# One stage for the third feed-forward and the last query projection, and products without a reader at the seams

## The chip, the cores and the metric

The kernel runs on one core of a Trainium2 chip. The core has five engines that run side by side and meet by semaphores: TensorE (PE in the profile: matrix products and transposes, results to PSUM), VectorE (DVE), ScalarE (ACT), GpSimd (POOL), and SyncE (SP), which issues the loads and stores. PSUM has eight banks of 128 x 512 f32. The metric is the device time of one execution in microseconds; the median of three runs is given. TensorE's clock has two levels, 1.2 and 2.4 GHz; the profile gives the granted clock of a stretch as a share of the upper one, so that 0.50 is the lower level.

## The reference

The input `x` is 32 sequences of 128 tokens with 128 features (4096 tokens), the context has the same shape. Four layers follow one another; each is a cross-attention of 16 heads of 8 on the layer-normed tokens, and a feed-forward with experts, both added to `x`:

```
for layer in range(4):
    x = x + attention[layer](layernorm(x), ctx, ctx)   # 0: causal; 2: mask input; 3: rotary q and k
    x = x + feed_forward[layer](layernorm(x))
```

The part that is rebuilt is the end of layer 2 and the start of layer 3. The feed-forward of layer 2 changes only the first 256 of the 4096 tokens (2 of the 32 tiles): eight experts, each a gated pair of products 128 x 256 and a down product, weighted by given routing weights:

```
gate = min(h @ Wg[e] + bg[e], 7);  up = clip(h @ Wu[e] + bu[e], -7, 7)
y = ((up + 1) * gate * sigmoid(1.702 * gate)) @ Wd[e] + bd[e]
x[tokens 0..255] += weight[token, e] * y
```

Layer 3 then needs the queries of all 4096 tokens, rotated: `q = (xn @ Wq + bq) * cos + rotate_half(xn @ Wq + bq) * sin`.

## The kernel before

All of `x` stays in SBUF as 32 tiles of 128 tokens (`x_sb`), in eight groups of four tiles (512 tokens). The work is a chain of blocks, one function each; inside a block every engine runs its own written-out program, and all engines meet at a barrier at the block's end. Nothing is scheduled: the order on an engine is the order in the code, and semaphores hold an instruction until its inputs are there. The blocks of a layer are `project` (queries), `attend` (attention), and the feed-forward: `route` and `gated_mlp` in layer 0; `route`, `places` and `routed_gelu` in layer 1; `ffn2` in layer 2; `route`, `dispatch` and the experts in layer 3. After layers 0 to 2 a small block clears the semaphores. Keys and values of the context are computed ahead, beside other blocks (`context_tensor`, `context_scalar`, `context_vector`).

`project` normalises a group of tokens, transposes it on TensorE (L354, four tiles), copies it from PSUM on ScalarE (L327) and multiplies it by the query weights (L361: one product of 512 columns). In layer 3 there is a second product with swapped weights (L363), and VectorE turns the queries in three steps (`turn`, L218 and L220, and the sum at L287). At the end VectorE spreads the first group of keys and of queries over the heads (`kbd` and `qbd`, L276), which the first scores need. In layer 0 it also converts the masks there, beside a small product for a bias (L368).

`attend` is a software pipeline over the 32 tiles. TensorE computes the scores of four heads at a time on 32 rows (L418), VectorE takes their maxima (L531), TensorE turns the maxima (L495), and only then the transposed scores (L427), ScalarE's exponentials (L573) and the products with the values (L471) begin. With three score banks, the first tiles go at the pace of a score, its mask products (L432 in layer 0, L434 in layer 2) and its maximum. At the end the pipeline drains over the rounds `i` = 34 to 37: normalised heads (`a_an`, L558), a transpose (L503), the output product (L521), the sum into `x_sb` (L543) and its statistics (L545).

`ffn2` transposes its two tiles, waits for all its weights, and runs eight experts on TensorE (L1452, L1461) with VectorE doing all sums and clips (L1506 to L1534) and ScalarE the sigmoid (L1476). It leaves new means and variances of the two tiles (L1543). The last projection begins after the block's end and the clearing of semaphores, with layer norm of all tiles (L84 to L94).

`route` transposes tokens (L921) and multiplies by the router's weights (L929); in layers 0 and 1 two groups of context products stand ahead of the first transposes on TensorE. `routed_gelu` computes the rotated keys of layer 3 (eight groups of context products), waits until they are kept, and then goes through its 48 blocks of 128 tokens: transpose (L1303), four products (L1311), gelu (L1342), four down products (L1321).

## Time and profile before

| | |
|---|---|
| median of three runs | 1443.85 us (1441.04 to 1448.38) |
| the profiled execution | 1446.9 us, of which its span 1445.1 us |
| busy in the span | TensorE 83%, VectorE 60%, ScalarE 46%, GpSimd 33% |
| feed-forward of layer 2, from the end of the attention to the last sum | 970.2 to 1005.0 us |
| last projection, from layer norm to the first scores | 1005.9 to 1036.8 us |
| first scores of the four attentions | 45.48, 382.95, 754.21 and 1036.80 us |

All positions are microseconds from the start of the span. Busy time of TensorE is that of matmuls whose ends are modelled, so that it says little about how well the engine is used. In a row of the timeline, the brackets give the time for which the engine was idle before the row and what ended that; "x4" counts instructions, and a product of f32 counts as two. The row's duration is from its first start to its last end, so neighbouring rows overlap by the depth of the pipeline.

### The profile page before, as it was taken

Reading aid. Unit: us, or ns where it says so; the run is one execution under the profiler, and the core shown is the slowest. Engines: PE = TensorE matmul, PEld = TensorE weight load, DVE = VectorE, ACT = ScalarE, POOL = GpSimd, SP = SyncE. Lnnn points to the kernel's source line nnn. Section 1 sums busy time; section 2 is a strip of 40 time slices with the busy share of each in tenths; the row PEclk is TensorE's granted clock in tenths of the full one; section 3 lists DMA queues with packets and bytes.
Section 4 is the critical chain, followed back from the end, with each engine's and each line's share of the span. In section 5 each row is a group of like instructions: output and inputs, shape, how many; then the busy total and the mean of one; then the engine's idle time right before and its main releaser. Section 6 shows DMA issues by size and latency. Waiting matters only on the chain. (4 is left out here: it accounts for less than half of the span.)

```text
span 1445.1 us, 36710 instructions
## 1 busy us (share of the span) xinstructions
PE 1195.3 (83%) x13655; PEld 797.0 (55%) x13663; DVE 870.0 (60%) x2226; ACT 661.3 (46%) x1633; POOL 476.2 (33%) x965
## 2 busy tenths in 40 slices
PE   6999997999899987899549999974799985496640
PEld 4566665566466655599525566543366655254430
DVE  4577756555678865633454555546778865783335
ACT  4355655222466664266433444442366666252210
POOL 0345511000255510624223343300155510177860
PEclk9799998999899999899868999987799995696555
DMA  6000002900000012123100000000000002503337
GB/s 195 1 3 3 3 3 64 289 10 1 1 3 2 3 41 93 52 84 95 54 13 1 3 2 3 2 22 39 0 3 2 2 2 71 204 31 53 53 40 290
DMA packets 70666, 66.43 MB, mean 46 GB/s; under 512 B 10656, under 2 KB 63968, under 8 KB 69728
## 3 DMA queue, kind: packets, MB, share of 16 engines
q1 hardware_dynamic: 62304, 54.67, 11.6%
q0 software_dynamic: 8192, 9.45, 3.4%
q8 instruction: 112, 1.84, 0.5%
q14 instruction: 58, 0.48, 0.1%
HBM read 39.65 MB, written 24.43 MB: 44 GB/s over the span
## 5 line engine op out<-in xcount | busy, mean ns | idle before, releaser
L531 DVE TENSOR_REDUCE a_m<-psum 128x4 f32<-128x512 f32 x512 | 329.6, 686 | 196.6 <-PE psum L434 88.5
L573 ACT ACTIVATE a_pt<-psum 128x512 f32<-128x512 f32 x512 | 294.2, 600 | 265.7 <-PE psum L462 265.7
L418 PE MATMUL psum<-h_kbd,v_sb 32*128 32x512 f32 x1024 | 318.3, 672 | 14.2 <-PEq L249 11.4
L427 PE MATMUL psum<-h_qbd,k_T 32*128 32x512 f32 x768 | 229.7, 653 | 0.0
L471 PE MATMUL psum<-a_pt,v_x 128*32 128x128 f32 x4096 | 138.4, 276 | 1.0 <-ACT a_at L601 1.0
L618 POOL CAST max_parts<-a_m 128x16 bf16<-128x16 f32 x128 | 25.3, 198 | 338.2 <-DVE a_m L531 338.2
L462 PEld LDWEIGHTS psum<-a_mt,minus_sb 32*128 32x128 bf16 x2048 | 85.8, 94 | 84.3 <-issue 69.5
L418 PEld LDWEIGHTS psum<-h_kbd,v_sb 32*128 32x128 f32 x1024 | 90.6, 191 | 65.2 <-issue 37.0
L471 PEld LDWEIGHTS psum<-a_pt,v_x 128*32 128x32 f32 x4096 | 104.0, 109 | 14.6 <-issue 1.6
L462 PE MATMUL psum<-a_mt,minus_sb 32*128 32x128 bf16 x2048 | 108.6, 216 | 0.0
L642 POOL TENSOR_SCALAR h_kbd<-k_T,head_of 128x512 f32<-128x512 f32 x84 | 57.3, 696 | 133.5 <-SPq L403 133.5
L434 PE MATMUL psum<-mask_sb,ident_rows 32*128 32x512 bf16 x1024 | 80.1, 382 | 0.0
L642 POOL TENSOR_SCALAR h_qbd<-v_sb,head_of 128x512 f32<-128x512 f32 x112 | 76.4, 695 | 0.0
L427 PE MATMUL psum<-h_qbd,ctx_T 32*128 32x512 f32 x256 | 76.2, 652 | 0.0
L190 PE MATMUL psum<-ctx_T,w_attn 128*128 128x512 f32 x64 | 43.6, 770 | 33.5 <-PEq L1133 9.2
L1342 ACT ACTIVATE e_h<-psum,e_w 128x128 f32<-128x128 f32 x192 | 54.9, 368 | 30.4 <-PE psum L1311 30.4
L427 PEld LDWEIGHTS psum<-h_qbd,k_T 32*128 32x128 f32 x768 | 64.7, 186 | 2.2 <-issue 1.2
L434 PEld LDWEIGHTS psum<-mask_sb,ident_rows 32*128 32x128 bf16 x1024 | 35.1, 94 | 50.1 <-issue 36.7
L595 ACT ACTIVATE a_mt<-psum 128x128 bf16<-128x128 bf16 x128 | 34.7, 271 | 54.3 <-PE psum L495 54.2
L1773 DVE TENSOR_SCALAR x_ys<-psum,x_rows 64x128 f32<-64x128 f32 x64 | 22.4, 350 | 57.5 <-DMA sum_rows<-x_ys,w_sumidx 40.3
L1270 POOL DMA_INDIRECT v_sb<-slots_y,w_slot x32 | 30.9, 964 | 74.6 <-DMA slots_y<-e_y 65.4
L1691 POOL DMA_INDIRECT sum_rows<-x_ys,w_sumidx x32 | 50.8, 1588 | 12.6 <-issue 7.9
(282 smaller groups left out, 2461.9 us busy)
## 6 DMA issues: line engine op xcount, KB each, us to landing
sum_rows<-zero_row SPq DMA_DIRECT2D x1, 8448.0 KB, 37.3
end_sums<-sum_rows SPq DMA_DIRECT2D x16, 512.0 KB, 8.3
w_up<-in_f_up SPq DMA_DIRECT2D x1, 4096.0 KB, 17.6
slots_x<-zero_row SPq DMA_DIRECT2D x2, 1536.0 KB, 9.9
e_xb<-slots_x SPq DMA_DIRECT2D x48, 64.0 KB
slots_y<-e_y SPq DMA_DIRECT2D x48, 64.0 KB
w_w<-in_f_w SPq DMA_DIRECT2D x1, 2064.0 KB, 8.9
ctx_T<-in_ctxT SPq DMA_DIRECT2D x4, 512.0 KB, 6.0
```

The lines of the kernel that those rows point to most:

```text
L190: last = nc.tensor.matmul(k_bank, s.wk, src, start=True, stop=True)
L418: return nc.tensor.matmul(score_bank[job % 3], c.qT[r, tokens(t)], c.kbd[r, t // GT % 2, :, within(t)], start=True, stop=not masked)
L427: nc.tensor.matmul(turned_bank[job % 3], c.keys[layer][r, tokens(t)], c.qbd[r, t // GT % 2, :, within(t)], start=True, stop=False)
L434: return nc.tensor.matmul(bank, c.ident_rows[r, s, :], c.mask[r, side, s].rearrange("p h k -> p (h k)"), start=False, stop=stop)
L462: last = nc.tensor.matmul(turned_bank[(4 * st + n) % 3][:, j * P:(j + 1) * P], c.minus[r, j, :], mt[r, st % 2, :], start=False, stop=j == 3)
L471: last = nc.tensor.matmul(pv[32 * g:32 * g + 32, f, :], c.vx[:, t % 2, h, :], pt[:, t % 2, h, :], start=odd == 0, stop=odd == 1)
L531: nc.vector.reduce_max(m[:, t % 2, 4 * r:4 * r + 4], score_bank[job % 3].rearrange("p (h k) -> p h k", h=4), AX).then_inc(maxed, 1)
L573: nc.scalar.activation(pt[:, t % 2, 4 * r:4 * r + 4, :].rearrange("p h q -> p (h q)"), turned_bank[job % 3], ACT.Exp, scale=scale).then_in ...
L595: nc.scalar.activation(mt[:, t % 2, :], mt_turned, ACT.Identity).then_inc(mt_ready, 1)
L642: last = nc.gpsimd.tensor_scalar(wide[:, g % 2, j, :], of[:, g * GN:(g + 1) * GN], c.head_of[:, j:j + 1], 1.0, ALU.mult, ALU.mult)
L1342: last = nc.scalar.activation(h[:, b % HB, k * P:(k + 1) * P], h_bank[b % 2][:, k * P:(k + 1) * P], ACT.Gelu, bias=w1[:, b % WB, FF + k:FF ...
L1691: nc.gpsimd.indirect_dma_start(c.sum_rows[:, :], bass.IndirectOffsetOnAxis(ap=c.sum_idx[:, y:y + 1], axis=0), ys[:, y % 2, :], None, compu ...
```

## The change

First, a helper `hold_clock` issues products of the identity with 512 columns of attention weights into a PSUM bank whose content nobody needs; nobody reads them, they wait for nothing and signal nothing. They stand on TensorE at the end of `project` (4, 3 and 3 in layers 0 to 2), in the last four rounds of every `attend` (one each), in layer 3's `route` after the gate weights have landed (4), in `routed_gelu` ahead of the blocks (4), and in `ffn2` (8, 1 and 5).

Second, `project` is no longer called for layer 3; `ffn2` does its work. The token groups are taken in the order 1 to 7 and then 0, since only group 0 holds tiles that the feed-forward changes. Seven groups are normalised, transposed, multiplied and turned beside the eight experts; group 0 comes at the end, with a layer norm of its own for the two changed tiles. Banks 5 to 7 serve the queries, with one bank where `project` had two. The expert weights move into the room of the keys that layer 2 has done with (`k_T`). The semaphore clearing now stands between this stage and the last attention.

```diff
+def hold_clock(nc, c, bank, count):
+    for _ in range(count):
+        nc.tensor.matmul(bank, c.ident[:], c.wa[:, 0].rearrange("p n f -> p (n f)"), start=True, stop=True)
...
                 last.then_inc(bv_psum, 1)
+            hold_clock(nc, c, c.bank[7], (4, 3, 3, 6)[layer])
...
                     nc.tensor.matmul(y, at_sb[:, t % 2, :], wo, start=True, stop=True).then_inc(y_psum, 1)
+                if i >= NT + 2:
+                    hold_clock(nc, c, score_bank[0], 1)
...
             pe.wait_ge(gate_in, 16)
+            if big:
+                hold_clock(nc, c, c.bank[7], 4)
...
             pe.wait_ge(keys.v_kept, NG)
+            hold_clock(nc, c, c.bank[7], 4)
...
+    ORDER = (1, 2, 3, 4, 5, 6, 7, 0)
+    qt_bank, q_banks = c.bank[5], (c.bank[6], c.bank[7])
...
+            def turn_tokens(k):
+                pe.wait_ge(qn_ready, k + 1)
+                if k >= 1:
+                    pe.wait_ge(qt_ready, k)
+                for j in range(GT):
+                    last = nc.tensor.transpose(qt_bank[:, j * P:(j + 1) * P], qn[:, k % 2, j, :], c.ident[:])
+                last.then_inc(qt_psum, 1)
+
+            def queries(k):
+                pe.wait_ge(qt_ready, k + 1)
+                if k >= 1:
+                    pe.wait_ge(turned, k)
+                nc.tensor.matmul(q_banks[0], c.wa[:, 3, 0, :], qnT[:, k % 2, :], start=True, stop=True)
+                nc.tensor.matmul(q_banks[1], c.wrot[:, 0, :], qnT[:, k % 2, :], start=True, stop=True).then_inc(q_psum, 1)
...
                     last.then_inc(y_psum, 1)
+                if i < NG - 1:
+                    turn_tokens(i)
+                if 1 <= i < NG:
+                    queries(i - 1)
+            hold_clock(nc, c, xt_bank, 8)
+            turn_tokens(NG - 1)
+            hold_clock(nc, c, xt_bank, 1)
+            queries(NG - 1)
+            hold_clock(nc, c, xt_bank, 5)
...
+            normalize(0)
             act.wait_ge(xt_psum, 1)
...
                 nc.scalar.activation(sig[:, e % 2, :], gate[:, e % 2, :], ACT.Sigmoid, scale=ALPHA).then_inc(sig_ready, 1)
+                if e < NG - 1:
+                    keep(e)
+                if e + 1 < NG - 1:
+                    normalize(e + 1)
             load_table(nc, c, ACT.Sqrt)
+            act.wait_ge(late_var, 1)
+            nc.scalar.activation(root[:], veps[:], ACT.Sqrt).then_inc(late_root, 1)
+            load_table(nc, c, ACT.Exp)
+            normalize(NG - 1)
+            keep(NG - 1)
...
+            expand(c.kbd, c.keys[3])
             dve.wait_ge(loaded, 16 * len(loads))
...
             for i in range(EX + 3):
                 b = i % 2
+                if 0 <= i - 2 < NG - 1:
+                    turn_queries(i - 2)
...
+            nc.vector.scalar_tensor_tensor(last_shift[:], c.mv[:, 0:TILES, 0], -1.0, rstd[:], ALU.mult, ALU.mult
+                                           ).then_inc(late_shift, 1)
+            turn_queries(NG - 1)
+            dve.wait_ge(q_ready, NG)
+            expand(c.qbd, c.qT)
...
-                        project(nc, c, layer, own)
+                        if layer < 3:
+                            project(nc, c, layer, own)
                         attend(nc, c, layer, own)
```

On VectorE, in the loop over the experts, a round before is (`e_` names are the experts', `x_sb` the tokens):

```order
L1506 TENSOR_SCALAR e_gate<-psum,e_bgu 128x256
L1508 TENSOR_SCALAR e_up<-psum,e_bgu 128x256
L1513 TENSOR_TENSOR e_glu<-e_gate,e_sig 128x256
L1517 TENSOR_SCALAR e_up<-e_up 128x256
L1523 TENSOR_TENSOR e_inter<-e_glu,e_up 128x256
L1528 TENSOR_TENSOR e_yb<-psum,e_bdown 128x256
L1534 SCALAR_TENSOR_TENSOR x_sb<-e_yb,e_cw,x_sb 128x128 x2
```

and now, with `q_rot` the two parts of a group's queries and `v_sb` the room of the turned queries:

```order
L225 SCALAR_TENSOR_TENSOR q_rot<-psum,b_cols,rope_sb 128x512
L227 SCALAR_TENSOR_TENSOR q_rot<-psum,b_cols,rope_sb 128x512
L1579 TENSOR_TENSOR v_sb<-q_rot 128x512
L1607 TENSOR_SCALAR e_gate<-psum,e_bgu 128x256
L1609 TENSOR_SCALAR e_up<-psum,e_bgu 128x256
L1614 TENSOR_TENSOR e_glu<-e_gate,e_sig 128x256
L1618 TENSOR_SCALAR e_up<-e_up 128x256
L1624 TENSOR_TENSOR e_inter<-e_glu,e_up 128x256
L1629 TENSOR_TENSOR e_yb<-psum,k_T 128x256
L1635 SCALAR_TENSOR_TENSOR x_sb<-e_yb,e_cw,x_sb 128x128 x2
```

The three instructions that turn a group of queries stood in the projection (L218, L220, L287) and now stand ahead of each expert's seven.

On TensorE, from the last experts to the start of the last projection, before:

```order
L1452 MATMUL psum<-e_xT,e_wgu 128x256 x2
L1461 MATMUL psum<-e_wdown,e_inter 128x128 x6
L1421 UNCONDITIONAL_BRANCH
L343 UNCONDITIONAL_BRANCH
L354 MATMUL psum<-ident_sb,p_xn 128x128 x8
L361 MATMUL psum<-p_xnT,w_attn 128x512
L363 MATMUL psum<-p_xnT,w_rot 128x512
```

and now, up to the first scores of the last attention (L426); L132 are the products without a reader:

```order
L1504 MATMUL psum<-k_T,e_inter 128x128 x4
L132 MATMUL psum<-w_attn,ident_sb 128x512 x8
L1479 MATMUL psum<-ident_sb,q_xn 128x128 x4
L132 MATMUL psum<-w_attn,ident_sb 128x512
L1486 MATMUL psum<-q_xnT,w_attn 128x512
L1487 MATMUL psum<-q_xnT,w_rot 128x512
L132 MATMUL psum<-w_attn,ident_sb 128x512 x5
L1441 UNCONDITIONAL_BRANCH
L417 UNCONDITIONAL_BRANCH
L426 MATMUL psum<-h_kbd,v_sb 128x512 x8
```

Only the last group's transposes and queries are left behind the experts, with products on both sides of them.

On TensorE, at the end of layer 0's attention, before (L503 is the transpose, L521 the output product, L190 and L197 the context products of `route`):

```order
L503 MATMUL psum<-ident_sb,a_an 128x128
L512 MATMUL psum<-ident_sb,a_pvs 128x128 x2
L521 MATMUL psum<-w_attn,a_at 128x128
L503 MATMUL psum<-ident_sb,a_an 128x128
L521 MATMUL psum<-w_attn,a_at 128x128 x2
L403 UNCONDITIONAL_BRANCH
L910 UNCONDITIONAL_BRANCH
L190 MATMUL psum<-ctx_T,w_attn 128x512
```

and now:

```order
L511 MATMUL psum<-ident_sb,a_an 128x128
L520 MATMUL psum<-ident_sb,a_pvs 128x128 x2
L529 MATMUL psum<-w_attn,a_at 128x128
L132 MATMUL psum<-w_attn,ident_sb 128x512
L511 MATMUL psum<-ident_sb,a_an 128x128
L529 MATMUL psum<-w_attn,a_at 128x128
L132 MATMUL psum<-w_attn,ident_sb 128x512
L529 MATMUL psum<-w_attn,a_at 128x128
L132 MATMUL psum<-w_attn,ident_sb 128x512 x2
L411 UNCONDITIONAL_BRANCH
L920 UNCONDITIONAL_BRANCH
L197 MATMUL psum<-ctx_T,w_attn 128x512
```

The output products keep their order, and a product without a reader follows each of the last three, two the last one.

## Rows read from the trace of the kernel before

**Rows 1.** Stretches: length, busy us of PE, PEld, DVE, ACT, POOL, clock, DMA, GB/s.
```profile
979.70:984.20 4.50, 4.47 (x11) 3.57 (x12) 2.55 (x10) 0.58 (x2) 0.00 (x0) 0.50 0.00 0
984.20:998.20 14.00, 9.14 (x47) 6.39 (x45) 13.64 (x43) 2.33 (x6) 0.00 (x0) 0.99 0.00 0
...
1005.10:1015.50 10.40, 5.45 (x14) 3.07 (x15) 1.48 (x7) 8.94 (x21) 0.00 (x0) 0.52 0.00 2
```

**Rows 2.** Timeline of VectorE, two experts and one query group: start, length, instruction.
```profile
989.86 0.47 DVE L1506 TENSOR_SCALAR e_gate<-psum,e_bgu 128x256 f32<-128x256 f32 x1
...
992.50 0.48 DVE L1506 TENSOR_SCALAR e_gate<-psum,e_bgu 128x256 f32<-128x256 f32 x1
...
1017.75 0.75 DVE L218 SCALAR_TENSOR_TENSOR p_rot<-psum,b_cols,rope_sb 128x512 f32<-128x512 f32 x1
```

**Rows 3.** Timeline, VectorE and TensorE, from layer norm to the last attention's scores.
```profile
1005.94 0.18 DVE L84 TENSOR_SCALAR ln_veps<-mean_var 128x32 f32<-128x32 f32 x1 [0.90 <-PEq L64]
...
1009.63 1.12 PE L354 MATMUL psum<-ident_sb,p_xn 128*128 128x128 f32 x4 [6.66 <-ACT p_xn L319]
...
1015.50 0.75 DVE L218 SCALAR_TENSOR_TENSOR p_rot<-psum,b_cols,rope_sb 128x512 f32<-128x512 f32 x1 [7.61 <-PE psum L363]
...
1034.82 1.67 DVE L276 TENSOR_SCALAR h_qbd<-v_sb,head_of 128x512 f32<-128x512 f32 x4
...
1036.80 2.08 PE L418 MATMUL psum<-h_kbd,v_sb 32*128 32x512 f32 x6 [6.58 <-PEq L249]
```

**Rows 4.** Stretches of TensorE in two attention starts: length, busy, clock, DMA, GB/s.
```profile
45.90:62.70 16.80, 16.80 (x97) 0.50 0.00 1
...
386.90:393.90 7.00, 7.00 (x34) 0.51 0.01 4
```

**Rows 5.** Timeline of TensorE: two products of 512 columns back to back.
```profile
1017.90 1.02 PE L361 MATMUL psum<-p_xnT,w_attn 128*128 128x512 f32 x2
1018.76 1.02 PE L363 MATMUL psum<-p_xnT,w_rot 128*128 128x512 f32 x2
```

**Rows 6.** Timeline of TensorE: first turned maxima in layers 1 and 3.
```profile
389.33 0.29 PE L495 MATMUL psum<-ident_bf,max_parts 128*128 128x128 bf16 x1
...
1045.08 0.29 PE L495 MATMUL psum<-ident_bf,max_parts 128*128 128x128 bf16 x1
```

**Rows 7.** Timeline of TensorE: first scores of layers 0, 1 and 2.
```profile
45.48 1.89 PE L418 MATMUL psum<-h_kbd,v_sb 32*128 32x512 f32 x4 [2.79 <-PEq L249]
...
382.95 1.13 PE L418 MATMUL psum<-h_kbd,v_sb 32*128 32x512 f32 x6 [1.03 <-PEq L249]
...
754.21 1.13 PE L418 MATMUL psum<-h_kbd,v_sb 32*128 32x512 f32 x4 [1.03 <-PEq L249]
```

**Rows 8.** Timeline of VectorE: maxima of two pairs in layer 2's start.
```profile
758.76 1.29 DVE L531 TENSOR_REDUCE a_m<-psum 128x4 f32<-128x512 f32 x2 [1.27 <-PE psum L434]
762.90 1.29 DVE L531 TENSOR_REDUCE a_m<-psum 128x4 f32<-128x512 f32 x2 [2.85 <-PE psum L434]
```

**Rows 9.** Timeline of TensorE: first context products and transposes in routes 0, 1.
```profile
219.11 1.37 PE L190 MATMUL psum<-ctx_T,w_attn 128*128 128x512 f32 x2 [1.88 <-PEq L403]
...
224.35 1.04 PE L921 MATMUL psum<-ident_sb,r_xn 128*128 128x128 f32 x8
...
536.46 2.05 PE L190 MATMUL psum<-ctx_T,w_attn 128*128 128x512 f32 x2 [1.87 <-PEq L403]
...
542.09 1.04 PE L921 MATMUL psum<-ident_sb,v_sb 128*128 128x128 f32 x8
```

**Rows 10.** Timeline of TensorE and ScalarE: first block of the routed loop.
```profile
607.14 0.41 PE L1303 MATMUL psum<-ident_sb,e_xb 128*128 128x128 f32 x2 [0.73 <-ACT last_values L209]
...
610.39 1.14 ACT L1342 ACTIVATE e_h<-psum,e_w 128x128 f32<-128x128 f32 x4 [2.47 <-PE psum L1311]
```

**Rows 11.** Last route: TensorE's first transposes; the gate weights' issue, us to landing.
```profile
1195.80 1.09 PE L921 MATMUL psum<-ident_sb,r_xn 128*128 128x128 f32 x4 [5.65 <-ACT r_xn L873]
...
w_gate<-in_f_gate SPq DMA_DIRECT2D x1, 32.5 KB, 1.8
```

72 lines of the change are left out of this document (67 added, 5 removed).

## Prediction

> **What bounds the kernel now.** I read the busy time and granted clock by stretch first, then the timeline of one engine at a time at each place that the diff touches. Around the third feed-forward the stretches [rows 1] show three things. The expert loop (984.20 to 998.20) has VectorE busy 13.64 of 14.00 us, TensorE only 9.14, at a granted clock of 0.99: VectorE bounds it. The stretch before it (979.70 to 984.20) has TensorE at 0.50, the lower of its two levels, 1.2 GHz. Between the loop and the turning of the queries (1005.10 to 1015.50) VectorE works 1.48 of 10.40 us. The timeline of VectorE then gives the periods [rows 2]: one expert 992.50 - 989.86 = 2.64 us, one group of turned queries 2.24 us (eight of them; from 1015.50 [rows 3] to 1017.75). At the seam [rows 3] VectorE starts layer norm after 0.90 us of block end and semaphore clearing, the first token transposes are 3.69 us later (1005.94 to 1009.63), VectorE waits 7.61 us for the first rotated queries, expands the queries (1.67 us), and the last attention's first scores are at 1036.80.
>
> The other touched places are clock questions. All four attentions have 7 to 17 us at 0.50 in their first 20 us; the longest and the shortest stretch are in [rows 4].
>
> **The stage that is merged.** The work of VectorE stays, except that 1.67 us of key expansion goes into the wait for the weights before 979.70. Its order is new: each expert's 2.64 us gets a group's 2.24 us, 4.88 us a round. Rounds at full clock ask of TensorE 0.86 (gate and up), 0.43 (down), 0.43 (transposes) and 1.71 (queries), 3.4 us in all: one product of 512 columns costs 0.86 us at full clock [rows 5], the others in proportion to their columns, and all of them twice that at half clock. ScalarE has four normalisations and a copy a round, which it does now within 2.24 us [rows 2], and one sigmoid. So VectorE bounds the merged loop, as it bounds both halves now.
>
> Step by step: expert 0, a group's transposes and expert 1 take TensorE from 979.70 to 984.0 at half clock (1.7 + 0.85 + 1.7). The second group is normalised only after expert 0's sigmoid, so the first rotated queries land near 987.3 (an estimate from these durations). From there VectorE does one round without accumulation (3.9), five full rounds (24.4), a last one without gate and up (4.0), and two experts' sums (2.1): 1021.7. Statistics 1.0, layer norm to transposes 3.7 as now [rows 3]: 1026.4. The eight products that nobody reads start after the last down product, at about 1019.2, and end after 6.9 us, at 1026.1: just hidden. Then transposes 0.6, one product 0.86, two query products 1.9, turning 2.24, expansion 1.67: 1033.5. The five last products end at 1033.9, and the 0.90 us of semaphore clearing, which now stands ahead of the attention, gives 1034.7 against 1036.80: **-2.1 us**. If the half clock of the first stretch lasts two query products longer, 1.7 us of it goes.
>
> A reader should doubt the clock in this loop, since TensorE pauses 1.5 of every 4.9 us. The present loop has 0.99 with TensorE idle a third of the time [rows 1], so I keep full clock. The Trainium skill (TensorE: Matmul & The Clock Gate, A second HAM failure mode: psum-queue depth-cycling) says that frequent short idles between groups of matmuls can make the clock swing between its two levels. In the present loop the trace disagrees with it; what it would do in the new one is rival (c).
>
> **The start of the last attention.** Now it begins at half clock; with products up to its start it begins at full. Layer 1's attention has the same shape (no mask) and begins at full clock already: the first turned maxima are at 389.33, 6.4 us after the start at 382.95 [rows 6, 7]; layer 3's are at 1045.08, 8.3 us after 1036.80. I take **-1.7**; the bounds are 0 (the clock falls at once) and -4 (it stays).
>
> **The other three attention starts.** The idle before the first scores gives TensorE's last end: 42.69, 381.92 and 753.18 [rows 7]. The products queue there with nothing to wait for: four need 3.4 us, three 2.6 us. In layers 1 and 2 the pause is only 1.03 us, so with 0.35 us for the block's end (an estimate from the 0.90 with two such ends in [rows 3]) the first scores come 2.6 + 0.35 - 1.03 = 1.9 us later (1.4 if the block's end does not wait for TensorE's completion); everything in the attention is behind them. In layer 0 the pause is 2.79 us, held by VectorE's masks: 3.4 + 0.35 - 2.79 = 0.95 late. What is bought: layers 1 and 2 start at full clock already and lose it inside their sparse start, at 386.90 [rows 4], 5 us after the last projection product. Moving that product moves the fall, but not to the dense part. In layer 2 a pair of scores costs 1.27 us of VectorE's waiting beside 1.29 of reductions at full clock, 2.85 beside the same at half [rows 8]: 1.58 us a pair. One pair more at full speed would pay 1.2 of the 1.9: I take **+0.7** there, **+0.9** in layer 1 (1.0 gained), and in layer 0, two pairs at about 1.0 each since its mask products are shorter, **-1.1**. Bounds: the full delay, +4.8 for the three; and the clock kept throughout, -8.
>
> The Trainium skill (same page, Part 3, The mechanism) says that matmuls start and end strictly in program order, which means that a score cannot pass the products ahead of it; no run here shows it. Without that rule these starts would lose nothing, and the sum would be 4.8 us lower.
>
> **The drains and the routes behind them.** Four products stand in each attention's last rounds. The first two stand in pauses in which TensorE waits for VectorE's sums, a little shorter than a product (I take 0.2 us on the chain, an estimate), the last two run beside VectorE's last sums and moments. After layers 0 and 1 TensorE at once does two context groups, now mostly at half clock: 219.11 to 224.35 and 536.46 to 542.09 [rows 9]. Each group is one product of 512 columns and four of 128; at full clock four times 0.86 plus 0.2 is 3.6 us, so the transposes behind them come 1.6 and 2.0 us earlier. VectorE has the normalised tokens by then, and the rest of the route is TensorE's. With 0.2 for the first drain: **-1.4 and -2.0**; bounds 0 and -3.6. After layer 2 the loads are waited for anyway: 0.
>
> **The routed loop and the last route.** In layer 1's blocks, four products (3.4 us) stand between the last context product and the first block's transpose at 607.14 [rows 10], whose input is there. The first gelu at 610.39 comes at about 612.2, +1.8; the four products of a block then take 0.86 us less than at half clock, and one such step stands in the chain of the first blocks: **+1.0** (bounds -0.8, +1.8). In the last route four products start when the gate weights land (1.8 us after issue [rows 11], about 1194.0) and end at 1197.4, while the transposes could start at 1195.80. ScalarE waits 0.9 longer, but each group costs it 2.3 instead of 2.45 us once TensorE is at full clock, three times before VectorE's chain begins: **0** (bounds -0.5, and +5 if the four run at half clock, 6.9 us).
>
> **Sum.** -2.1 - 1.7 + 0.7 + 0.9 - 1.1 - 1.4 - 2.0 + 1.0 + 0 = -5.7 us. The profiled execution took 1446.9 (its span 1445.1 and 1.8 around it), 3 us above the median of 1443.85; I apply the difference to the median: **1438**.
>
> **Rivals.**
> (a) *The clock survives the sparse starts.* For: the added products end just where the scores begin. Against: layer 1 begins at full clock and lost it by 386.90. Worth: layer 0 five pairs (-5.0 + 0.95), layer 1 -0.4, layer 2 3.4 pairs (-5.4 + 1.9), layer 3 -2.1 - 3.8, routes -3.4, loop +1.0: -16, so 1428.
> (b) *The products don't move the clock where it matters, and only their length counts:* delays +4.8 and +1.8 stay, the routes win 1.7, the merge 2.1 and its attention 1.7: +1, so 1445. For: three of the places have pauses shorter than the products.
> (c) *Slower: the clock falls in the merged loop, in TensorE's pauses.* Then a round is TensorE's, twice 3.4 = 6.8 us instead of VectorE's 4.88, and the eight products at its end take 13.7 us instead of 6.9: they end 6.5 us after the last group is ready. With half of the seven rounds at half clock this is -5.7 + 6.5 + 6.7 = +7.5, with all of them +14; I price it at +11, 1455. It decides from about three rounds at half clock. For it: TensorE's pause of 1.5 us a round; against it the 0.99 of the present loop, whose pauses are as frequent [rows 1].
>
> **How the numbers follow.** Forecast 0.50 with its own range 1433 to 1443; (a) 0.16; (b) 0.24; (c) 0.10. A measurement of this kernel tells 0.5% (7.2 us) from no change. Faster than 1436.6: all of (a) and two fifths of the forecast, 0.36; slower than 1451: all of (c), 0.10; the rest 0.54. Of (c) nearly all lies above the range's upper end, of (a) a part below its lower one. The range for 8 in 10 runs from 1428 to 1450.
>
> **What would show it.** Right: the last attention's first scores 2 us earlier after 979.70 and its first turned maxima 6.4 us behind them; VectorE rounds of 4.9 us; the first route transposes 3.6 us after the context products begin; layers 1 and 2 with their first scores 1.9 us later and half clock inside the start. Wrong: granted clock of 1.00 through any attention start (a), rounds above 5 us or half clock at the eight products (c).

## The result, and the profile after

The change makes the kernel slightly slower. The changed kernel took 1447.31 us (median of 20 runs, 1441.69 to 1456.5) beside 1442.53 us for the one before (20 runs, 1441.04 to 1449.79): ratio 1.0024, 95% interval [1.0013, 1.0035]. A second set of runs gave 1.0027 [1.0003, 1.0050]. By these ratios it is 3.5 to 3.9 us above, where 5.7 us below was forecast; that lies within the wide range of the prediction (1428 to 1450), but on the other side of no change.

The profiled execution took 1449.2 us (span 1447.2, granted clock 0.888 in place of 0.874). The clock is higher in the mean and the time is longer, so the first thing to read is where. One profile of each kernel, cut at landmarks of the trace ("last sums" is the end of the last statistics of an attention; the last column has the prediction's terms). Some of these differences belong to the one execution that was profiled, as the experiments show. A fall of the clock is, from here on, a stretch at the lower level, 0.50.

| stretch, us | before | after | difference | forecast |
|---|---|---|---|---|
| start to layer 0's first scores | 45.48 | 46.92 | +1.44 | (next row) |
| layer 0's attention, to the last sums | 172.39 | 169.93 | -2.46 | -1.1 with the row above |
| route and feed-forward of layer 0 | 144.18 | 140.19 | -3.99 | -1.4 |
| projection of layer 1 | 20.90 | 22.40 | +1.50 | (next row) |
| layer 1's attention | 152.29 | 153.49 | +1.20 | +0.9 with the row above |
| layer 1's route | 30.06 | 31.47 | +1.41 | -2.0 |
| routed feed-forward | 168.19 | 167.98 | -0.21 | +1.0 |
| projection of layer 2 | 20.72 | 21.97 | +1.25 | (next row) |
| layer 2's attention | 214.86 | 213.60 | -1.26 | +0.7 with the row above |
| drain of layer 2, to the experts' weights | 10.54 | 10.63 | +0.09 | 0 |
| weights to the last attention's first scores | 57.19 | 55.52 | -1.67 | -2.1 |
| last attention | 154.00 | 156.36 | +2.36 | -1.7 |
| last route | 52.41 | 54.52 | +2.11 | 0 |
| last feed-forward, finish | 198.18 | 198.55 | +0.37 | 0 |

**The loop of the merged stage does what was forecast; its end does not.** The busy times and clock by stretch of the changed kernel (length, then PE, PEld, DVE, ACT, POOL, clock, DMA, GB/s; compare [rows 1]):

```profile
978.60:985.00 6.40, 5.22 (x18) 3.98 (x19) 3.67 (x13) 3.20 (x8) 0.00 (x0) 0.73 0.00 0
985.00:1015.00 30.00, 24.57 (x99) 14.73 (x97) 28.32 (x66) 14.25 (x34) 0.00 (x0) 1.00 0.00 1
1015.00:1020.00 5.00, 3.18 (x7) 1.95 (x8) 4.79 (x16) 0.00 (x0) 0.00 (x0) 0.66 0.00 0
1020.00:1027.00 7.00, 7.00 (x21) 3.18 (x20) 1.24 (x9) 3.83 (x8) 0.00 (x0) 1.00 0.00 0
```

VectorE is busy 28.32 of the loop's 30.00 us and the clock stays at 1.00: VectorE bounds it and rival (c) did not happen. VectorE's timeline gives the round (it answers to [rows 2]):

```profile
992.02 0.48 DVE L1607 TENSOR_SCALAR e_gate<-psum,e_bgu 128x256 f32<-128x256 f32 x1
996.71 0.48 DVE L1607 TENSOR_SCALAR e_gate<-psum,e_bgu 128x256 f32<-128x256 f32 x1
```

A round is 4.69 us (4.88 forecast). TensorE's timeline at the stage's end and the last attention's start (it answers to [rows 3, 6]; L132 is a product that nobody reads):

```profile
1017.80 7.94 PE L132 MATMUL psum<-w_attn,ident_sb 128*128 128x512 f32 x16
1025.58 0.60 PE L1479 MATMUL psum<-ident_sb,q_xn 128*128 128x128 f32 x4
...
1028.69 4.46 PE L132 MATMUL psum<-w_attn,ident_sb 128*128 128x512 f32 x10
1034.10 1.13 PE L426 MATMUL psum<-h_kbd,v_sb 32*128 32x512 f32 x6 [0.96 <-PEq L64]
...
1041.35 0.29 PE L503 MATMUL psum<-ident_bf,max_parts 128*128 128x128 bf16 x1
```

The eight products took 7.9 us instead of 6.9, since the clock was low for part of 1015 to 1020. They were forecast to be just hidden, and were not: ScalarE had normalised the last group by 1023.58, and its transposes (L1479) begin 2.0 us later, behind the products. ScalarE's row:

```profile
1022.72 0.86 ACT L1534 ACTIVATE q_xn<-x_sb,q_shift,ln_rstd 128x128 f32<-128x128 f32 x2
```

The stage is 55.5 us long. The scores then begin at full clock, but the first turned maxima are 7.25 us behind them, not 6.4, and the attention as a whole is longer than before.

**The projection ends.** TensorE at layer 1's start (it answers to [rows 6, 7]):

```profile
376.41 2.74 PE L132 MATMUL psum<-w_attn,ident_sb 128*128 128x512 f32 x6
379.44 1.13 PE L426 MATMUL psum<-h_kbd,v_sb 32*128 32x512 f32 x6 [0.30 <-PEq L256]
...
384.93 0.29 PE L503 MATMUL psum<-ident_bf,max_parts 128*128 128x128 bf16 x1
```

The delay is near what was worked out: 2.74 us of products and 0.30 of block end in place of 1.03 us of pause, and 1.5 us in the table. The first turned maxima come 5.49 us after the scores instead of 6.38. But the stretches behind them show what the forecast had not:

```profile
379.40:384.80 5.40, 4.62 (x16) 1.80 (x16) 4.19 (x7) 0.00 (x0) 4.07 (x7) 1.00 0.01 3
384.80:395.00 10.20, 10.20 (x75) 6.34 (x78) 4.81 (x8) 3.70 (x8) 4.47 (x13) 0.50 0.00 1
```

The clock falls 5.4 us behind the first scores, and the fall lasts 10.2 us. Without these products (a kernel of the experiments below, merge_drains_end, same columns) it falls after 4.0 us for 6.8:

```profile
377.40:381.40 4.00, 3.25 (x13) 1.40 (x14) 2.84 (x5) 0.00 (x0) 2.79 (x4) 1.00 0.00 0
381.40:388.20 6.80, 6.80 (x32) 3.28 (x31) 3.60 (x6) 1.36 (x3) 3.67 (x10) 0.51 0.01 4
```

**The routes.** TensorE's context products and first transposes in the routes of layers 0 and 1 of the changed kernel (they answer to [rows 9]):

```profile
218.22 1.10 PE L197 MATMUL psum<-ctx_T,w_attn 128*128 128x512 f32 x2 [0.30 <-PEq L411]
...
221.80 1.04 PE L933 MATMUL psum<-ident_sb,r_xn 128*128 128x128 f32 x8
```
```profile
534.30 1.10 PE L197 MATMUL psum<-ctx_T,w_attn 128*128 128x512 f32 x2 [0.30 <-PEq L411]
...
537.88 1.04 PE L933 MATMUL psum<-ident_sb,v_sb 128*128 128x128 f32 x8
```

Both are 3.58 us apart, as forecast. But in layer 1's route the clock then falls twice behind these transposes:

```profile
541.80:548.60 6.80, 6.80 (x29) 5.77 (x27) 2.55 (x10) 2.48 (x5) 0.00 (x0) 0.50 0.85 359
548.60:555.40 6.80, 6.80 (x58) 6.32 (x57) 1.82 (x8) 4.15 (x11) 0.00 (x0) 1.00 0.00 0
555.40:558.80 3.40, 3.40 (x11) 2.37 (x11) 3.33 (x16) 0.20 (x1) 0.00 (x0) 0.50 0.00 0
```

In the kernel before, the fall covers the head of this route (the context products) and is over before the transposes at 542.09:

```profile
535.30:540.60 5.30, 4.14 (x11) 2.88 (x12) 4.49 (x22) 2.75 (x5) 0.00 (x0) 0.50 0.53 164
540.60:564.40 23.80, 19.43 (x146) 16.69 (x144) 15.21 (x67) 14.16 (x31) 0.00 (x0) 1.00 0.39 164
```

So more than the 1.9 us won at the head is lost: from the first transposes to the route's end it takes 26.52 us, 23.21 in the kernel before. The loop behind it starts no earlier: the first gelu is at 610.35, as in [rows 10], although the route began 2.3 us earlier.

**The last route.** TensorE, and the clock by stretch (they answer to [rows 11]):

```profile
1193.58 5.40 PE L132 MATMUL psum<-w_attn,ident_sb 128*128 128x512 f32 x8 [2.05 <-DMA w_gate<-in_f_gate]
1198.81 1.04 PE L933 MATMUL psum<-ident_sb,r_xn 128*128 128x128 f32 x8
```
```profile
1193.60:1197.10 3.50, 3.50 (x5) 1.44 (x6) 0.18 (x1) 3.37 (x9) 0.00 (x0) 0.52 0.42 140
1197.10:1204.00 6.90, 5.52 (x34) 3.94 (x33) 0.00 (x0) 4.55 (x12) 0.00 (x0) 0.99 0.27 86
1204.00:1210.00 6.00, 6.00 (x30) 6.00 (x31) 1.38 (x2) 5.90 (x16) 0.00 (x0) 0.50 0.37 111
```

The four products take 5.4 us, not 3.4, because the clock is at its lower level from 1193.60 to 1197.10, while they run; the full clock behind them lasts 6.9 us. A second profile of the same kernel (after_again, below) shows that this isn't always so.

### The profile page after: what moved, and what is told of

Its sections match the earlier page's. It is cut to its first block and busy times, and to the rows that moved or that the text cites. A ratio compares the mean times of both kernels' runs of the same rounds, so it can differ in the third digit from the quotient of the medians.

```text
span 1447.2 us, 36894 instructions
## 1 busy us (share of the span) xinstructions
PE 1228.5 (85%) x13751; PEld 808.7 (56%) x13759; DVE 870.9 (60%) x2227; ACT 659.9 (46%) x1633; POOL 474.2 (33%) x965
## 5 line engine op out<-in xcount | busy, mean ns | idle before, releaser
L426 PE MATMUL psum<-h_kbd,v_sb 32*128 32x512 f32 x1024 | 316.3, 667 | 4.6 <-DVE a_m L541 2.8
L426 PEld LDWEIGHTS psum<-h_kbd,v_sb 32*128 32x128 f32 x1024 | 89.0, 189 | 56.4 <-issue 28.2
L197 PE MATMUL psum<-ctx_T,w_attn 128*128 128x512 f32 x64 | 43.2, 764 | 27.9 <-PEq L1145 9.2
L1811 POOL DMA_INDIRECT sum_rows<-x_ys,w_sumidx x32 | 50.8, 1587 | 12.7 <-issue 7.9
```

Source lines behind the costliest of these rows:

```text
L197: last = nc.tensor.matmul(k_bank, s.wk, src, start=True, stop=True)
L426: return nc.tensor.matmul(score_bank[job % 3], c.qT[r, tokens(t)], c.kbd[r, t // GT % 2, :, within(t)], start=True, stop=not masked)
L1811: nc.gpsimd.indirect_dma_start(c.sum_rows[:, :], bass.IndirectOffsetOnAxis(ap=c.sum_idx[:, y:y + 1], axis=0), ys[:, y % 2, :], None, compu ...
```

## The experiments

Every kernel ran in 12 timed runs beside the kernel before; the kernel before itself was profiled twice more. Theory A: the places are separable, and the products at the projection ends, in the routed loop and in the last route cost more than they give, while merge and drains pay. Theory B: the merged stage itself costs. Theory C: any product shifts the clock's phase (when its falls come) for all that follows, so nothing adds up.

**merge_alone** takes out every added product:

```diff
-            hold_clock(nc, c, c.bank[7], (4, 3, 3, 6)[layer])
...
-                if i >= NT + 2:
-                    hold_clock(nc, c, score_bank[0], 1)
...
-            if big:
-                hold_clock(nc, c, c.bank[7], 4)
...
-            hold_clock(nc, c, c.bank[7], 4)
...
-            hold_clock(nc, c, xt_bank, 8)
...
-            hold_clock(nc, c, xt_bank, 1)
...
-            hold_clock(nc, c, xt_bank, 5)
```

> Leaves out all the added products that nobody reads and keeps the merged stage. Theory A (the products cost their own length at the project ends and in the last route and only move the half clock about inside the attention starts; the merge itself gains its 1.7 us): about 1441, ratio to before 0.998 to 0.9995, with the first scores of the last attention 1.5 to 2.5 us earlier behind the weights' landing, and 1193.6 to 1195.8 free of products again. Theory B (the merged stage is what costs: the last attention begins in a worse phase of the clock because of it): no faster than the changed kernel, 1446 or more, with the last attention again about 157 us long (154.9 before). Theory C (the products make the clock's phase vary from run to run: the changed kernel's runs spread over 15 us): the median falls and the spread of the runs shrinks to that of before.

Measured: 1445.34 us, ratio 1.0009 [0.9989, 1.0030]. The stage won its 1.7 us (55.47), but TensorE begins the last attention out of a 4.84 us pause, at half clock, as the kernel before does:

```profile
1031.73 2.08 PE L425 MATMUL psum<-h_kbd,v_sb 32*128 32x512 f32 x6 [4.84 <-PEq L64]
...
1040.01 0.29 PE L502 MATMUL psum<-ident_bf,max_parts 128*128 128x128 bf16 x1
```

The time did not follow theory A (1441), nor B's 1446 clearly, and B's attention of 157 us did not come (154.2). The runs' spread, 12.8 us in 12 runs, is not clearly below the changed kernel's 14.8 in 20 and above the 10.1 of the kernel before in 35, so that C's forecast did not come true either.

**no_project_ends**, **no_drains** and **no_loop_no_last_route** each leave one group out of the changed kernel:

```diff
-            hold_clock(nc, c, c.bank[7], (4, 3, 3, 6)[layer])
```

> Leaves out the four, three and three products behind the projections of layers 0 to 2. Theory A: these starts come 0.9, 1.9 and 1.9 us earlier at most and the attentions lose at most half of that again: 1 to 3 us faster than the changed kernel, 1444.5 to 1446. Theory of the prediction (layer 0 wins 1.1 by them, layers 1 and 2 lose 0.7 and 0.9): 0.5 us faster than the changed kernel. A theory in which the clock survives the starts because of them: slower than the changed kernel by 3 us or more.

Measured: 1439.12 us, ratio 0.9984 [0.9961, 1.0007]. The changed kernel has 1.0024, so these ten products cost 0.4%, about 6 us by the middle values: more than theory A said, and far from the prediction's 0.5. Its interval does not overlap with that of the changed kernel's first set (with the second's, by 0.0004).

```diff
-                if i >= NT + 2:
-                    hold_clock(nc, c, score_bank[0], 1)
```

> Leaves out the four products in the last rounds of each attention. Prediction's terms (routes behind layers 0 and 1 win 1.4 and 2.0 by them): 3.4 us slower than the changed kernel, about 1450. Theory A, by the profile of the changed kernel (layer 0's route 1.5 us shorter, layer 1's 1.4 us longer, since the clock falls later inside the route): about 0, 1446 to 1448. In both the first transposes of the routes of layers 0 and 1 stand again 5 us or more behind the start of the context products.

Measured: 1454.59 us, ratio 1.0065 [1.0041, 1.0090], 0.4% above the changed kernel: the drains pay, 5 to 6 us by the middle values, though the intervals don't exclude the predicted 3.4; theory A's reading of one profile (nothing) was wrong. In this kernel the last route's four products ran at half clock throughout, which took 6.49 us:

```profile
1191.00 6.49 PE L132 MATMUL psum<-w_attn,ident_sb 128*128 128x512 f32 x8 [3.51 <-DMA w_gate<-in_f_gate]
1197.33 1.04 PE L931 MATMUL psum<-ident_sb,r_xn 128*128 128x128 f32 x8
```

```diff
-            if big:
-                hold_clock(nc, c, c.bank[7], 4)
...
-            hold_clock(nc, c, c.bank[7], 4)
```

> Leaves out the four products ahead of the routed loop and the four ahead of the last route. By the profile of the changed kernel the last route's first transposes came 3.0 us later and its end 2.1 us later behind those products, which ran at half clock at first: theory A expects 2 to 3 us faster than the changed kernel, 1444 to 1445, and the last route's transposes 4.1 us behind the last moments as before. The prediction's terms (+1.0 in the loop, 0 in the last route) expect 1.0 faster. A theory in which these products pay by the clock behind them expects slower.

Measured: 1445.10 us, ratio 1.0011 [0.9994, 1.0027]: 0.13% (1.9 us) under the changed kernel by the ratios, though the intervals overlap. In its profile the last route's transposes are back at 5.14 us behind the last sums (8.35 in the changed kernel).

**after_again** is the changed kernel, unedited.

> The changed kernel once more, unedited, for a second profiled execution and times beside the kernels below. Theory A (the 17 us of half clock in the last attention of the first profile were one phase of the clock among several, since three kernels with the same products there took 6.38 us to the first turned maxima and 145.4 to 145.9 us from there to the last sums): 6.4 and 145.7 us there, all else within 1 us of the first profile's stretches (last route's transposes 6.5 to 9 us behind the last sums, project ends 1.5 us late). Theory B (the products do this to the last attention): again over 148 us. Times: median 1445 to 1449 in both.

Measured: 1448.30 us, ratio 1.0027 [1.0003, 1.0050]. The last attention's start (TensorE's timeline) and the stretch at half clock in it, then that of the first profile:

```profile
1042.64 1.13 PE L426 MATMUL psum<-h_kbd,v_sb 32*128 32x512 f32 x6 [0.96 <-PEq L64]
...
1049.02 0.29 PE L503 MATMUL psum<-ident_bf,max_parts 128*128 128x128 bf16 x1
```
```profile
1046.00:1052.80 6.80, 6.80 (x30) 3.26 (x30) 4.32 (x7) 1.30 (x3) 3.87 (x10) 0.54 0.00 0
```
```profile
1036.70:1053.80 17.10, 17.10 (x99) 9.11 (x100) 7.75 (x12) 4.08 (x9) 5.96 (x17) 0.50 0.00 0
```

6.38 us to the maxima and 145.66 from there: 4.3 us less than in the first profile, in the same kernel. So the +2.36 of the table belongs to one execution, as A said. But A's "all else within 1 us" failed: layer 0's attention was 4.2 us longer here. The four products of the last route ran at full clock this time, behind the same pause as in the first profile:

```profile
1197.77 3.70 PE L132 MATMUL psum<-w_attn,ident_sb 128*128 128x512 f32 x8 [2.03 <-DMA w_gate<-in_f_gate]
```

One profile doesn't tell what a product at a seam is worth.

**best_places** keeps merge, its products, the drains and layer 0's four; **best_one_at_starts** adds one product in layers 1 and 2; **merge_and_drains** keeps nothing but those two; **merge_drains_end** is merge_and_drains with the merged stage's own products:

```diff
-            hold_clock(nc, c, c.bank[7], (4, 3, 3, 6)[layer])
+            hold_clock(nc, c, c.bank[7], (4, 0, 0, 0)[layer])
...
-            if big:
-                hold_clock(nc, c, c.bank[7], 4)
...
-            hold_clock(nc, c, c.bank[7], 4)
```

(the first line is `(4, 1, 1, 0)` in best_one_at_starts, and gone in the two others; merge_and_drains also lacks the 8, 1 and 5)

> The changed kernel without the products that the profiles so far show losing: those behind the projections of layers 1 and 2, ahead of the routed loop and ahead of the last route. Kept: the merged stage with its products, the drains, layer 0's project end. Theory A (places are separable; by the profiles against merge_alone the drains give 1.5 + 2.4 us in layer 0, and 1.9 - 3.3 + 3.5 in layer 1, layer 0's start 1.1, the last attention 1.9): 9 us below merge_alone, 8 below before: 1433 to 1436, ratio 0.993 to 0.996. Theory C (every product shifts the clock's phase for all that follows, so places don't add): within 3 us of before, 1441 to 1446.

> As best_places, with one product each behind the projections of layers 1 and 2, where the changed kernel has three. Theory A (what those products cost is 0.86 us each less the pause of 1.03 us that hides one, plus 2.2 us in layer 1 because the half clock then falls later and lasts 10.2 in place of 6.8 us): the first scores of layers 1 and 2 come at most 0.3 us later, and the rest depends on whether the half clock still falls 4 us behind the first scores: within 2 us of best_places. If one product is enough to move the fall: layer 1's attention behind the first turned maxima takes 148 in place of 145.7 us, and the time is 2 us above best_places.

> The merged stage and the drain products alone: no product behind any projection, in the routed loop, the last route or the merged stage. Theory A: 6 us below merge_alone (layer 0's first transposes 4.95 in place of 6.48 us behind the last sums and its feed-forward 112.0 in place of 114.4 us; layer 1's 4.95 in place of 6.85, the rest of its route 26.5 in place of 23.2, the routed feed-forward 164.9 in place of 168.5): 1437 to 1440. And against best_places it is 3 us slower, all of it in layer 0's first 57 us and in the last attention's start (8.3 in place of 6.4 us). Theory C (places don't add): within 3 us of merge_alone.

> The merged stage with the products at its own end, and the drains; no product behind the projections of layers 0 to 2, in the routed loop or in the last route. Theory A (places add): layer 0's products bring nothing in the mean (the first turned maxima come 2 to 3 us earlier, but in three of six profiles with them the rest of that attention was 4 us longer, in none of four without), so this is as fast as best_places or up to 1 us faster: 1437 to 1440, ratio 0.995 to 0.998, and the last attention takes 6.38 + 145.7 us. Theory C (places don't add): anywhere from 1437 to 1446.

Measured: best_places 1439.85 us, 0.9974 [0.9953, 0.9995]; best_one_at_starts 1440.23, 0.9967 [0.9945, 0.9990], layer 1 as without the product (6.37 and 145.68 us); merge_and_drains 1440.68, 0.9999 [0.9978, 1.0021]; merge_drains_end 1440.36, 0.9966 [0.9943, 0.9989]. By the ratios, the forecasts hold for merge_drains_end and best_one_at_starts. For best_places 1433 to 1436 was too low: less than half of what A summed arrived. And merge_and_drains is no faster than the kernel before, where A had 1437 to 1440 at a ratio that would be near 0.997: the drains' gain doesn't show there beside the merge without its products. What the merged stage's own products do is seen from the clock by stretch, without them (merge_and_drains: the stage's end, the attention's start, the rest) and with them (merge_drains_end: the end, then the first three stretches of the attention):

```profile
1010.30:1026.50 16.20, 4.89 (x8) 1.89 (x8) 7.10 (x23) 3.82 (x8) 0.00 (x0) 0.50 0.00 0
1026.50:1047.80 21.30, 20.51 (x112) 10.70 (x114) 9.01 (x15) 4.09 (x9) 8.58 (x19) 0.50 0.00 1
1047.80:1058.00 10.20, 10.20 (x156) 6.81 (x153) 7.47 (x16) 6.92 (x17) 5.62 (x14) 1.00 0.01 2
```
```profile
1009.30:1026.00 16.70, 15.78 (x36) 6.60 (x34) 7.23 (x23) 3.82 (x8) 0.00 (x0) 0.90 0.00 0
1026.00:1029.80 3.80, 3.02 (x12) 1.21 (x12) 2.62 (x5) 0.00 (x0) 2.59 (x3) 1.00 0.01 2
1029.80:1036.60 6.80, 6.80 (x30) 3.27 (x31) 3.87 (x6) 1.36 (x3) 3.87 (x10) 0.52 0.01 2
1036.60:1047.00 10.40, 10.40 (x154) 6.54 (x150) 6.43 (x12) 6.14 (x15) 5.46 (x13) 0.99 0.01 2
```

Without them TensorE works 4.89 of 16.20 us at the stage's end, and the lower level lasts 21.3 us into the attention; with them it lasts 6.8 us.

**drains_on_before** and **project_ends_on_before** put one part alone on the kernel before:

```diff
+                if i >= NT + 2:
+                    hold_clock(nc, c, score_bank[0], 1)
```

> The kernel before with the products in the attentions' last rounds and nothing else. Theory A: layer 0's first transposes 4.95 in place of 6.48 us behind the last sums, with its feed-forward 3 us better in all, layer 1's route and routed feed-forward 2 us better: 5 us below before, ratio 0.9955 to 0.998. If the drains only move the half clock (theory C): within 0.2% of before. Against merge_and_drains it tells what the merged stage alone is worth in the time: 1.7 us slower than that if the merge brings what the trace of its stage shows, not slower if something outside that stage takes it back.

Measured: 1438.75 us, ratio 0.9971 [0.9950, 0.9993]; run again beside other kernels 1442.11 us, 0.9993 [0.9970, 1.0017], where 3 to 4 us below were expected again. So a gain of 4 us in one set and of 1 us, not clear of no change, in the other. It is not slower than merge_and_drains (0.9999), so what the merge wins in its own stage is not seen in the time there.

```diff
+            hold_clock(nc, c, c.bank[7], (0, 3, 3, 0)[layer])
```

> The kernel before with three products that nobody reads behind the projections of layers 1 and 2, and nothing else. Theory A (they lose what the stretches of the profiles show in every kernel that has them: in layer 1 a start 1.7 us later and an attention 1.4 us longer, in layer 2 1.5 and 1.1 us): 4 to 7 us above before, ratio 1.003 to 1.005; layer 1's first turned maxima 5.4 us behind its first scores in place of 6.38, and the rest of that attention 148 in place of 145.8 us. Prediction's terms (0.9 and 0.7): 1.6 us above before, ratio 1.001. If this cost belongs to the merged kernel alone (its program, not the products): within 0.1% of before.

Measured: 1446.23 us, ratio 1.0022 [1.0004, 1.0041], 3.2 us above: a loss without the merged stage, too. Its size lies between theory A's 4 to 7 and the prediction's 1.6, and the interval holds both. Its profile shows why A was too sure: the delay is there (22.73 us from the end of layer 0's feed-forward to the scores, 20.90 before), but this time the stretch at half clock in layer 1's attention was short:

```profile
383.10:389.00 5.90, 5.12 (x21) 2.16 (x25) 4.70 (x8) 0.16 (x1) 4.34 (x7) 0.98 0.00 0
389.00:392.40 3.40, 3.40 (x23) 2.26 (x23) 1.66 (x3) 1.20 (x3) 2.10 (x6) 0.53 0.03 7
```

That attention took 150.5 us; the four other profiles with these products have 153.5 to 153.7, the twelve without any 152.0 to 152.3.

**Repeats.** merge_alone_2 and merge_drains_end_2 ran beside drains_on_before_2, and the kernel before was profiled twice more:

> merge_alone, unedited, for times beside before: if the merged stage by itself gains the 1.6 us of its trace, ratio 0.999; if something outside the stage takes it back, 1.000 to 1.002 again.

> merge_drains_end, unedited, for times beside drains_on_before_2. If the merged stage with its own products gains what the trace of its stage and of the last attention shows (1.6 + 1.9 us): 3.5 us faster than drains_on_before_2. If it gives that back elsewhere: the same.

> The kernel before, unedited, for a second profiled execution: the first one took 1446.9 us, 4 above the median of its runs. If the stretches outside the change are as long in any execution, all of them agree within 0.5 us, the tail behind the last route included (198.2 us). If the first profile held unlucky phases of the clock, one or two stretches (layer 0's route and feed-forward, 137.7; layer 2's attention, 214.9) are 2 us shorter here.

> As before_again, for a third profiled execution of the kernel before: which stretches take one of two lengths, and which are the same in all three.

Measured: merge_alone_2 1445.40 us, 1.0005 [0.9987, 1.0022]; merge_drains_end_2 1440.68 us, 0.9970 [0.9951, 0.9990], 0.2% under drains_on_before_2, with overlapping intervals. For merge_alone_2 that is the second of the two cases; for merge_drains_end_2 it is near the 3.5 us expected. The kernel before took 1442.7 and 1443.7 us in its new profiles: layer 2's attention 213.4 and 212.2 us in place of 214.9, and layer 0's attention 175.2 in one of them beside 172.3 and 172.4. Such jumps come without any added product.

merge_drains_end is the version that beats both kernels: 0.3% below the one before in two sets, with both intervals below 1.

## Why the prediction was wrong, point by point

The eighteen profiles of this case, one execution each, have or lack each part, so each term has a mean with and without it (the number of profiles in brackets; best_one_at_starts is left out of the rows on layers 1 and 2; "without" the merged stage means the kernels that still have the projection of layer 3):

| part, stretch | without, us | with, us | measured | forecast |
|---|---|---|---|---|
| merged stage with its products | 57.17 (6) | 56.09 (9) | -1.1 | -2.1 |
| last attention behind it | 153.88 (6) | 152.55 (9) | -1.3 | -1.7 |
| three products, layers 1 and 2: project ends | 20.80 and 20.07 (12) | 22.56 and 21.58 (5) | +3.3 | +3.8 |
| the attentions of layers 1 and 2 behind them | 152.15 and 213.35 (12) | 152.94 and 214.38 (5) | +1.8 | -2.2 |
| layer 0's four, start and attention | 217.89 (12) | 217.79 (6) | -0.1 | -1.1 |
| drains: last sums to first transposes, layers 0 and 1 | 6.73 and 6.76 (7) | 4.95 and 4.94 (11) | -3.6 | -3.4 |
| drains: rest of layer 0's route and feed-forward | 136.87 (7) | 136.30 (11) | -0.6 | 0 |
| drains: rest of layer 1's route | 23.22 (7) | 26.82 (11) | +3.6 | 0 |
| drains, without the loop's four: routed feed-forward | 167.22 (6) | 164.58 (8) | -2.6 | 0 |
| the loop's four, beside the drains | 164.58 (8) | 168.53 (3) | +4.0 | +1.0 |
| last route's four: last sums to first reduction | 12.14 (14) | 13.54 (4) | +1.4 | 0 |

The measured column adds up to +4.8 us, near the 3.5 to 3.9 in the time; the forecast adds up to -5.7. Of the 10.5 us between them, 3.5 belong to the starts of layers 1 and 2, 3.0 to the routed loop, 1.4 to the merged stage with its attention, 1.4 to the last route, 1.0 to layer 0 and 0.2 to the drains.

**What sets an attention's length** shows when the eighteen profiles are sorted by the time at half clock in the 30 us behind its first scores (the number of profiles in brackets):

| at half clock, us | layer 1's attention, us | layer 2's | the last |
|---|---|---|---|
| 3.4 | 150.5 (1) | | |
| 6.8 | 152.0 to 152.3 (13) | 212.2 to 212.4 (3) | 151.8 to 152.3 (8) |
| 10.2 | 153.5 to 153.7 (4) | 213.2 to 213.6 (10) | |
| 12.0 to 13.7 | | 214.7 to 215.0 (5) | 153.5 to 154.2 (7) |
| 17.1 to 21.3 | | | 156.3 to 157.7 (3) |

A microsecond at half clock costs an attention about 0.4 us, with products ahead of it or without. Layer 0 follows the same slope, from 168.8 us at 6.8 to 176.6 at 27.3. So products ahead of an attention cost their delay, and give or take 0.4 us for each microsecond by which the fall behind them is shorter or longer.

**The merge** was right in its loop: VectorE's rounds and the full clock. In its length it gave half of what was forecast. Without its products the stage takes 55.5 us in all three profiles (-1.7); with them it takes 55.5 to 57.2, since a fall of 3.4 us (6.8 in two of the nine, which won nothing) begins shortly ahead of the eight products, and they stand ahead of the last group, where the prediction had them "just hidden". Its own steps also add up to 1035.0, not 1034.7, which makes -1.8 of the -2.1. What was not foreseen is that the merged stage without its products can make the last attention longer (154.2, 157.65 and 156.3 us beside 153.9): TensorE works little in its last 16 us, and the half clock behind the first scores then lasts 12.7, 21.3 and 18.1 us, 12.0 to 12.6 in the kernels without the merge. In the mean that takes back what the stage wins, which fits merge_alone's time; three profiles don't show more. With the products both together give 2.4 of the 3.8 us forecast.

**The step that failed most** is this one of the three attention starts: "One pair more at full speed would pay 1.2 of the 1.9: I take +0.7 there, +0.9 in layer 1 (1.0 gained)". The delays were right within 0.4 us each, and a gain up to the first turned maxima is there (5.46 in place of 6.38 us in layer 1). The error was to hold the half clock's length fixed and only move its beginning ("Moving that product moves the fall, but not to the dense part"): in layer 1 the fall that begins later lasted 10.2 us in place of 6.8 in four of five profiles, and by the table above the attention is then 1.4 us longer, not 1.0 shorter; in layer 2 it lasted 10.2 or 13.7 with the products and 6.8 to 13.7 without. The two layers lose 5.1 us where 1.6 was forecast; no_project_ends and project_ends_on_before show the loss in the time. Why the fall lasts longer when it begins later is open. In layer 0 the term was near: from the end of the bias products, the last work of its projection, to the first scores it takes 3.73 us in place of 2.79 (0.94 late, 0.95 forecast), and to the last sums 175.2 in place of 176.2 in the mean. The row of the table has -0.1 because the bias products themselves came 0.9 us later in the six kernels with the four products, ahead of any of these; why is not known.

**The drains** were right at the head of the routes, and in their sum by luck: the clock that was kept falls later, inside layer 1's route (10.2 us at half clock there in ten of the eleven profiles; about 6.1 in six of the seven without), and the routed feed-forward behind it is faster in the mean (all four rows together: -3.2). Of its 2.6 us, 1.1 lie ahead of the first gelu, where in most profiles 15.3 us in place of 17.8 are at half clock; the rest lies in the loop, which takes 118.4 to 123.7 us with 22 to 27 us of it at half clock and isn't longer with more of it, so that it can be scatter, as the -0.6 in layer 0 can. I had charged the half clock to the place where it stood before, as if it could only vanish.

**The routed loop**: the step "the four products of a block then take 0.86 us less than at half clock, and one such step stands in the chain of the first blocks: +1.0" failed in its second half. From the route's end to the first gelu the four cost 2.3 us beside the drains (45.97 against 43.67; 1.8 forecast), and the loop behind took 122.6 us in place of 120.9: nothing of it came back, although the fall at the first blocks (608.9 to 612.3 in the kernel before) is gone with them. The 2.3 us are the same within 0.1 in all three profiles; the rest of the +4.0 is within the loop's scatter. In the time, leaving out these four and those of the last route gave 1.9 us, not the 5.4 of the two rows, so the size stays open.

**The last route**: the step "four products start when the gate weights land and end at 1197.4" assumed full clock. In two of the four profiles they had it (3.70 us each), and VectorE's first reduction came 0.3 us late, near the 0 taken; in the other two they ran 5.40 and 6.49 us, and it came 2.0 and 2.9 late. The bound "+5 if the four run at half clock" held that; the value taken gave it no weight.

**The rivals.** (b)'s 1445 came nearest, in part by luck. Half of it happened, that length counts where the pause is shorter than the products; but "don't move the clock" was wrong, since they moved it at nearly every place, and made layer 1's fall longer in four of five profiles. (a) did not happen: no attention start kept its clock. (c) did not in the loop; at the eight products the clock did fall, in all nine profiles, for 3.4 or 6.8 us.

Not settled: from the last route's end to the last index of `dispatch` (`w_sumidx`) it takes 57.8 us in the mean of the twelve kernels with the merged stage and 57.2 in the six without, partly by the collision below, which eight of the twelve meet and none of the six; why was not tried. And how large the merge's gain is in the time stays open within about 3 us.

## What to carry to other kernels

A product that nobody reads moved stretches at half clock here and changed their length; price both. In this kernel it paid where TensorE would otherwise be idle (the drains) and ahead of an attention that would begin at half clock (the last one: 6.8 us of it behind the first scores in eight of nine profiles, in place of 12 or more). It lost ahead of starts that had the full clock already (layers 1 and 2), and where the pause was shorter than the products. Effects of a few microseconds that hang on the clock need several profiles and an interval over many runs: one profile of the kernel before was 4 us above its own median.

## What the runs showed of the hardware

The same program shows different stretches at half clock from execution to execution: 17.1 and 6.8 us in the last attention's start of the changed kernel, 4.3 us of its time. The Trainium skill (TensorE: Matmul & The Clock Gate, What's actually happening) says of the beginning of a kernel that the outcome varies with the gate's phase; here it varies in the middle of one. It puts the cost of that beginning below 1% of a typical span. The 4.3 us here are 0.3% of the span, but as much as the change.

A small operation of VectorE in `dispatch`, in the last feed-forward, takes 1.27 us instead of 0.19 when it meets GpSimd. The timeline of both engines in merge_drains_end, and VectorE's same line in the kernel before, where GpSimd was between two operations:

```profile
1283.01 1.26 POOL L693 TENSOR_TENSOR s_h<-s_g,s_u 128x512 f32<-128x512 f32 x1 [1.34 <-ACT s_u L716]
```
```profile
1283.04 1.27 DVE L1751 TENSOR_SCALAR d_best<-d_best 64x64 f32<-64x64 f32 x1
1284.35 2.44 DVE L1753 TENSOR_TENSOR d_tok<-d_best,d_empty 64x64 f32<-64x64 f32 x2
```
```profile
1294.37 0.19 DVE L1635 TENSOR_SCALAR d_best<-d_best 64x64 f32<-64x64 f32 x1
1294.59 0.35 DVE L1637 TENSOR_TENSOR d_tok<-d_best,d_empty 64x64 f32<-64x64 f32 x2
```

The operation of 0.19 us begins 0.03 us after GpSimd's and ends with it. The Trainium skill (SBUF — State Buffer, Terms) describes a pair of ports that the two engines lock in turn for a whole instruction, and the rows agree with it. So a shift upstream, whatever its cause, can cost a microsecond here: the three operations above take 3.7 us in place of 0.54, and the 57.2 us of the kernel before are 58.4 in that kernel.
